# A mixture-of-experts routing stage rewritten: two picks by index, doubling sums, and one fp32 matrix of row numbers

### Which function is being tuned?

```python
logits = x_flat @ router_w.T + router_b              # 2048 tokens x 8 experts
probs = jax.nn.softmax(logits, axis=-1)
topk_w, topk_idx = jax.lax.top_k(probs, 2)
topk_w = topk_w / jnp.sum(topk_w, axis=-1, keepdims=True)
onehot = jax.nn.one_hot(topk_idx, 8)
coef = jnp.einsum('tk,tke->te', topk_w, onehot)
h = gelu(jnp.einsum('td,efd->tef', x_flat, w1) + b1[None])
y = jnp.einsum('tef,edf->ted', h, w2) + b2[None]
out = jnp.einsum('ted,te->td', y, coef)
```

### What does the change do?

The two experts of a token are picked one after the other: the largest logit, the lowest index among equals by a mark that falls with the index, and the same again with the first pick pushed far down. The weights come from the gap of the two logits. The running counts of 16 tiles are made in four doubling sums of whole tables, where 16 sums of 8 columns stood. The slot of each pick is the sum of pick times place. Tile and row of a slot come from rounding, where a comparison with 47 tile starts stood. One fp32 matrix holds the row numbers, where two fp32r matrices (46 columns each) held tile and partition; the 32 matmuls are therefore fp32 with 46 columns, where they were fp32r with 92. The router's bias is loaded in `ssm_output`, the zeros are made last on GpSimd, and `total` is multiplied ahead of `prefix`. The core of the diff:

```diff
@@ ssm_output
         def sp_start(sp):
-            sp.dma_start(rw[:, :, :], ...).then_inc(rw_loaded, 16)
+            sp.dma_start(rw[:, :, :], ...).then_inc(s.router_loaded, 16)
+            sp.dma_start(s.rb[:, :], d.router_b.rearrange("(a e) -> a e", a=1).to_broadcast([P, EXPERTS])) \
+                .then_inc(s.router_loaded, 16)
@@ route
-        at_tile = sb("at_tile", [P, 2 * TT, 2, SLOT_TILES], F32R)
-        in_row = sb("in_row", [P, 2 * TT, P], F32R)
+        in_row = sb("in_row", [P, 2 * TT, P])
-        slots_bank = ctx.enter_context(nc.psum_tensor("slots_bank", [P, 2, SLOT_TILES], F32))
+        slots_bank = ctx.enter_context(nc.psum_tensor("slots_bank", [P, SLOT_TILES], F32))
+        PARTS = [(0, 8), (8, 16), (16, 24), (24, 28), (28, 32)]
...
-            sp.dma_start(rb[:, :], ...).then_inc(loaded, 16)
...
         def _(pe):
-            nc.tensor.matmul(prefix_bank[:, :], earlier[:, :], flat, start=True, stop=True)
             nc.tensor.matmul(total_bank[:, :], ones[:, :], flat, start=True, stop=True).then_inc(counted, 1)
+            nc.tensor.matmul(prefix_bank[:, :], earlier[:, :], flat, start=True, stop=True).then_inc(counted, 1)
             pe.wait_ge(in_tile_ready, 1)
-            for a in range(2 * TT):
-                if a % 8 == 0:
-                    pe.wait_ge(in_row_ready, a // 8 + 1)
-                last = nc.tensor.matmul(slots_bank[:, :, :], in_row[:, a, :], at_tile[:, a, :, :], ...)
+            for n, (first, last) in enumerate(PARTS):
+                pe.wait_ge(in_row_ready, n + 1)
+                for a in range(first, last):
+                    product = nc.tensor.matmul(slots_bank[:, :], in_row[:, a, :], in_tile[:, a, :], ...)
...
         def _(dve):
+            def choose(i, among):
+                then(nc.vector.tensor_reduce(best[i][:, :], among, AX, ALU.max))
+                then(nc.vector.tensor_tensor(score[:, :, :], among, over(best[i][:, :], te), ALU.is_equal))
+                then(nc.vector.tensor_tensor(score[:, :, :], score[:, :, :], across(from_last[:, :], te), ALU.mult))
+                then(nc.vector.tensor_reduce(rank[:, :], score[:, :, :], AX, ALU.max))
+                then(nc.vector.tensor_tensor(pick[i][:, :, :], score[:, :, :], over(rank[:, :], te), ALU.is_equal))
...
-            nc.vector.tensor_tensor(before[:, :, :, :], across(L, tee), over(L, tee), ALU.is_gt)
-            then(nc.vector.tensor_tensor(same[:, :, :, :], across(L, tee), over(L, tee), ALU.is_equal))
-            then(nc.vector.tensor_tensor(same[:, :, :, :], same[:, :, :, :], lower ..., ALU.mult))
-            then(nc.vector.tensor_tensor(before[:, :, :, :], before[:, :, :, :], same[:, :, :, :], ALU.add))
-            then(nc.vector.tensor_reduce(place[:, :, :], before[:, :, :, :], AX, ALU.add))
-            nc.vector.tensor_scalar(chosen[:, :, :], place[:, :, :], 1.5, None, ALU.is_lt).then_inc(chosen_ready, 1)
+            choose(0, L)
+            then(nc.vector.scalar_tensor_tensor(others[:, :, :], pick[0][:, :, :], LOWEST, L, ALU.mult, ALU.add))
+            choose(1, others[:, :, :])
+            nc.vector.tensor_tensor(chosen[:, :, :], pick[0][:, :, :], pick[1][:, :, :], ALU.add).then_inc(chosen_ready, 1)
+            nc.vector.tensor_tensor(gap[:, :], best[1][:, :], best[0][:, :], ALU.subtract).then_inc(gap_known, 1)
...
-            for t in range(TT):
-                then(nc.vector.tensor_tensor(counts[:, t + 1, :], counts[:, t, :], total_bank[:, t * E:(t + 1) * E], ALU.add))
+            then(nc.vector.tensor_copy(a[:, PAD:, :], total_bank[:, :].rearrange("p (t e) -> p t e", e=E)))
+            for into, of, back in ((b, a, 1), (a, b, 2), (b, a, 4), (a, b, 8)):
+                then(nc.vector.tensor_tensor(into[:, PAD:, :], of[:, PAD:, :], of[:, PAD - back:PAD + TT - back, :], ALU.add))
...
-            for i, (away, pick) in enumerate(((FAR, ALU.min), (-FAR, ALU.max))):
-                ... six operations of 128x128
+            for i in range(2):
+                then(nc.vector.tensor_tensor(hit[i][:, :, :], pick[i][:, :, :], place[:, :, :], ALU.mult))
+            for i in range(2):
+                then(nc.vector.tensor_reduce(slot[:, :, i], hit[i][:, :, :], AX, ALU.add))
...
-            ... reached, tile_count, in_tile, at_tile[1], at_tile[0]: five operations of 128x1472 or 128x1504
+            then(nc.vector.tensor_scalar(tile[:, :], slots, 1.0 / P, -half, ALU.mult, ALU.add))
+            then(nc.vector.tensor_scalar(tile[:, :], tile[:, :], WHOLE, -WHOLE, ALU.add, ALU.add))
+            then(nc.vector.scalar_tensor_tensor(slots, tile[:, :], -float(P), slots, ALU.mult, ALU.add))
+            then(nc.vector.tensor_tensor(in_tile[:, :, :], over(tile[:, :], at), across(tile_index[:, :], at), ALU.is_equal))
+            nc.vector.tensor_tensor(in_tile[:, :, :], in_tile[:, :, :], over(number[:, :], at), ALU.mult).then_inc(in_tile_ready, 1)
+            for first, last in PARTS:
+                nc.vector.tensor_tensor(in_row[:, first:last, :], ..., ALU.is_equal).then_inc(in_row_ready, 1)
+            dve.wait_ge(exped, 1)
+            ... s.weight from gap: three operations of 128x16
             dve.wait_ge(slots_found, 1)
             then(nc.vector.tensor_scalar(empty[:, :], slots_bank[:, :], 0.0, None, ALU.is_equal))
-            then(nc.vector.tensor_scalar(read[:, :], slots_bank[:, 0, :], float(P), None, ALU.mult))
-            then(nc.vector.tensor_tensor(read[:, :], read[:, :], slots_bank[:, 1, :], ALU.add))
...
```

More of the change, by code:

```diff
@@ L1450, in ssm_output @@
         rw = ctx.enter_context(nc.sbuf_tensor("rw", [P, KD, EXPERTS], F32))
-        rw_loaded = ctx.enter_context(nc.semaphore("rw_loaded"))
         projected = ctx.enter_context(nc.semaphore("out_projected"))
@@ L1456, in sp_start @@
         def sp_start(sp):
-            sp.dma_start(rw[:, :, :], d.router_w_T.rearrange("(k p) e -> p k e", p=P)).then_inc(rw_loaded, 16)
+            sp.dma_start(rw[:, :, :], d.router_w_T.rearrange("(k p) e -> p k e", p=P)).then_inc(s.router_loaded, 16)
+            sp.dma_start(s.rb[:, :], d.router_b.rearrange("(a e) -> a e", a=1).to_broadcast([P, EXPERTS])) \
+                .then_inc(s.router_loaded, 16)
         def pool_start(pool):
@@ L1473, in pe_after @@
         def pe_after(pe, g):
-            pe.wait_ge(rw_loaded, 16)
+            pe.wait_ge(s.router_loaded, 32)
             for t in range(g * GT, (g + 1) * GT):
@@ L1517, in route @@
         E = EXPERTS
+        PAD = TT // 2
+        LOWEST = -3.0e38
+        WHOLE = 1.5 * 2.0 ** 23
+        PARTS = [(0, 8), (8, 16), (16, 24), (24, 28), (28, 32)]
         zeros = sb("zeros", [P, DIM])
-        rb = sb("rb", [P, E])
         earlier = sb("earlier", [P, P])
@@ L1524, in route @@
         block_index = sb("block_index", [P, BLOCKS])
+        from_last = sb("from_last", [P, E])
         logits = sb("logits", [P, TT, E])
[L1526 to L1529, removed]
+        others = sb("others", [P, TT, E])
+        score = sb("score", [P, TT, E])
+        rank = sb("rank", [P, TT])
+        best = [sb(f"best{i}", [P, TT]) for i in range(2)]
+        pick = [sb(f"pick{i}", [P, TT, E]) for i in range(2)]
+        hit = [sb(f"hit{i}", [P, TT, E]) for i in range(2)]
+        gap = sb("gap", [P, TT])
+        total = sb("total", [P, TT])
         chosen = sb("chosen", [P, TT, E])
-        total = sb("total", [P, TT])
-        counts = sb("counts", [P, TT + 1, E])
+        counts = [sb(f"counts{i}", [P, PAD + TT, E]) for i in range(2)]
         filled = sb("filled", [P, E, MAX_NB])
@@ L1540, in route @@
         place = sb("place", [P, TT, E])
-        masked = sb("masked", [P, TT, E])
-        hit = sb("hit", [P, TT, E])
         slot = sb("slot", [P, TT, 2])
-        tile_starts = sb("tile_starts", [P, SLOT_TILES + 1])
-        reached = sb("reached", [P, 2 * TT, SLOT_TILES + 1])
+        tile = sb("tile", [P, 2 * TT])
+        tile_index = sb("tile_index", [P, SLOT_TILES])
+        tile_starts = sb("tile_starts", [P, SLOT_TILES])
         in_tile = sb("in_tile", [P, 2 * TT, SLOT_TILES])
-        at_tile = sb("at_tile", [P, 2 * TT, 2, SLOT_TILES], F32R)
-        tile_count = sb("tile_count", [P, 2 * TT])
-        in_row = sb("in_row", [P, 2 * TT, P], F32R)
+        in_row = sb("in_row", [P, 2 * TT, P])
         row_index = sb("row_index", [P, P])
-        tile_number = sb("tile_number", [P, 2 * TT])
-        partition = sb("partition", [P, 1])
+        number = sb("number", [P, 2 * TT])
         empty_row = sb("empty_row", [P, 1])
@@ L1555, in route @@
         read = sb("read", [P, SLOT_TILES])
-        slots_bank = ctx.enter_context(nc.psum_tensor("slots_bank", [P, 2, SLOT_TILES], F32))
+        slots_bank = ctx.enter_context(nc.psum_tensor("slots_bank", [P, SLOT_TILES], F32))
         prefix_bank = ctx.enter_context(nc.psum_tensor("r_prefix", [P, TT * E], F32))
         total_bank = ctx.enter_context(nc.psum_tensor("r_total", [P, TT * E], F32))
-        loaded = sem("r_loaded")
         made = sem("r_made")
@@ L1564, in route @@
```

(146 more changed lines are left out.)

### What did one profiled run look like?

One profiled execution on the slowest core, in us unless ns is written; L12 is line 12 of the kernel. 1 busy time (PEld: TensorE's weight loads), 2 busy tenths in 40 slices (PEclk: granted clock), 3 DMA queues, 4 the chain that ended last, 5 costly groups with the idle time before them and its releaser, 6 DMA issues. The chain is left out here.

```text
span 2326.9 us, 65069 instructions
## 1 busy us (share of the span) xinstructions
PE 2122.3 (91%) x28676; PEld 1744.5 (75%) x28676; DVE 1439.7 (62%) x2624; ACT 1240.9 (53%) x1680; POOL 764.2 (33%) x566
## 2 busy tenths in 40 slices
PE   6999999999999999999999999697699986599993
PEld 4898889989989999999999998543133336599993
DVE  4655555555555555555555653546688875688885
ACT  2454555555555555555555555167799971355561
POOL 2223222222222222222222220000799961255551
PEclk8999999999999999999999999798799998699997
DMA  3111111111111111111111110214874422466663
GB/s 99 39 48 38 39 48 42 39 48 42 40 50 41 41 48 45 41 49 40 41 48 40 42 34 5 64 55 168 211 177 138 145 70 87 148 213 223 227 227 122
DMA packets 131138, 195.41 MB, mean 84 GB/s; under 512 B 18116, under 2 KB 109252, under 8 KB 130696
## 3 DMA queue, kind: packets, MB, share of 16 engines
q1 hardware_dynamic: 121832, 174.98, 25.0%
q0 software_dynamic: 4416, 12.06, 1.6%
q10 hardware_dynamic: 4608, 4.20, 0.5%
HBM read 159.61 MB, written 31.59 MB: 82 GB/s over the span
## 5 line engine op out<-in xcount | busy, mean ns | idle before, releaser
L540 DVE TENSOR_REDUCE max_part<-work 128x1 f32<-128x384 f32 (+1 forms) x1024 | 539.2, 570 | 246.1 <-PE work L668 222.7
L603 ACT ACTIVATE probs<-scores 128x1024 f32<-128x1024 f32 (+1 forms) x416 | 423.6, 1026 | 404.7 <-PE scores L693 389.8
L494 POOL TENSOR_TENSOR ctx_lo<-ctx_whole,ctx_hi 128x768 fp32r<-128x768 f32 (+1 forms) x128 | 232.1, 1813 | 1036.1 <-DVE ctx_hi L523 957.7
L535 DVE SCALAR_TENSOR_TENSOR keys_lo<-work,bk,keys_hi 128x384 fp32r<-128x384 f32 (+1 forms) x256 | 162.6, 635 | 263.8 <-ACT keys_hi L582 263.8
L1266 POOL TENSOR_TENSOR decay<-steps_in,xn 128x1024 f32<-128x1024 f32 x126 | 243.5, 1966 | 194.8 <-DMA steps_in<-scratch_results 177.6
L658 PE MATMUL work<-wv_hi,ctx_hi 128*128 128x256 f32 (+1 forms) x832 | 243.2, 292 | 2.1
L687 PE MATMUL scores<-q_hi,keys_hi 64*128 64x256 f32 (+1 forms) x1664 | 242.5, 283 | 0.0
L687 PE MATMUL scores<-q_hi,keys_lo 64*128 64x256 f32 (+1 forms) x1664 | 238.1, 277 | 0.0
L687 PE MATMUL scores<-q_lo,keys_hi 64*128 64x256 f32 (+1 forms) x1664 | 238.1, 277 | 0.0
L707 PE MATMUL acc<-probs,values 128*17 128x64 f32 x13312 | 230.5, 220 | 4.0 <-ACT probs L603 4.0
L658 PE MATMUL work<-wv_hi,ctx_lo 128*128 128x256 f32 (+1 forms) x832 | 233.8, 281 | 0.0
(11 more groups left out here) (234 smaller groups left out, 4615.4 us busy)
## 6 DMA issues: line engine op xcount, KB each, us to landing
xs<-in_w_T SPq DMA_DIRECT2D x46, 1024.0 KB
ctx_whole<-in_ctx_T SPq DMA_DIRECT2D x96, 384.0 KB, 3.2
steps_in<-scratch_results SPq DMA_DIRECT2D x256, 128.0 KB, 2.7
ctx_whole<-in_ctx_T SPq DMA_DIRECT2D x32, 449.0 KB, 3.4
scratch_results<-steps SPq DMA_DIRECT2D x16, 512.0 KB, 2.6
scratch_mixed<-mixed ACTq DMA_DIRECT2D x32, 128.0 KB, 1.7
scratch_z<-z SPq DMA_DIRECT2D x16, 256.0 KB, 3.7
zg<-scratch_z SPq DMA_DIRECT2D x16, 256.0 KB, 3.1
```

The lines of the kernel that those rows point to most:

```text
L494: nc.gpsimd.tensor_tensor(ctx_lo[c][:, :, 0:n], s.ctx_whole[c % 2][:, :, 0:n], ctx_hi[c][:, :, 0:n].bitcast(F32), ALU.subtract).then_inc(l ...
L535: nc.vector.scalar_tensor_tensor(keys_lo[par][:, m, start:start + n], bank[:, 0:n], s.bk[:, m:m + 1], keys_hi[par][:, m, start:start + n]. ...
L540: nc.vector.reduce_max(max_part[par][:, place(pair), c:c + 1], bank[:, 0:CHUNKS[c][1]], AX) \
L603: nc.scalar.activation(probs[slot][0:rows, :], scores[slot][0:rows, :], ACT.Exp, scale=1.0 / HD ** 0.5).then_inc(exp_done, 1)
```

### How fast was the old version?

| what | before |
|---|---|
| time, median of 3 runs | 2326.55 us (2326.25 to 2328.8) |
| profiled execution, its own time and span | 2328.61 us, span 2326.9 us |
| busy PE / DVE / ACT / POOL, share of the span | 91% / 62% / 53% / 33% |
| last `logits_bank` matmul ends, first `route` instruction starts | 1961.44 us, 1961.70 us |
| last VectorE instruction of `route` ends | 2000.55 us |
| gather issued, first matmul of `experts` starts | 2001.57 us, 2010.73 us |
| granted TensorE clock, 1962 to 2011 us | 0.50 |
| DMA traffic ahead of the gather is over by about | 1987 us |

### What happened to the run time?

The edit hardly moved the run time (-0.23%).

| what | before | after |
|---|---|---|
| median of 11 runs each | 2327.67 us (2325.5 to 2331.61) | 2322.43 us (2319.98 to 2327.05) |
| ratio after/before, 95% interval | | 0.9977 (0.9968 to 0.9986) |
| profiled execution, its time and span | 2328.61 us, 2326.9 us | 2322.43 us, 2320.7 us |
| last router matmul ends | 1961.44 us | 1960.72 us |
| first matmul of the experts starts | 2010.73 us | 2003.16 us |

The kernel is 5.2 us faster by the medians; the interval makes it 3.3 to 7.4 us. The routing is 6.85 us shorter.

A forecast was written before the change was run, and what follows sets the result against it. The prediction took a serial VectorE chain of about 39 us between the last router matmul and the gather as the bound. Saving 13.7 us there and losing 6.4 on the list nets 7.3: 2319.0 us, range 2315.0 to 2322.5.

The forecast's parts named there:

- VectorE starts sooner after the stage begins: Start of the routing's chain: with the bias loaded earlier, VectorE starts about 2.2 us sooner than at 1964.24.
- two picks by index, counting matmul first: From VectorE's start to the counts: 8.8 us become 5.4, thirteen 128x128 steps and a wait for totals; 3.4 saved.
- doubling sums in place of sixteen sums: Running counts on VectorE: sixteen sums took 3.10 us, five table-wide steps take 1.6; 1.5 us saved.
- slots, tiles and rows up to in_row: VectorE from the slots to in_row: 11.4 us become 5.3 with nine steps; 6.1 us saved.
- list matmuls in fp32: TensorE's 32 list matmuls: 64 passes at 0.21 us take 13.4 us where 7.03 were; 6.4 us lost.
- two steps less after the list: End of VectorE's chain: two steps of 0.24 us leave.
- a longer list would bring the clock back: TensorE during the list: if the longer stretch of matmuls brings the clock back half-way, 3 us more are gained.
- The strongest case for a slower kernel: List matmuls: a fp32 pass costs 0.4 us, 64 take 26 us, the time is 2332; slower given 0.02.
- stored rows and weights wouldn't bind: Before the experts: stored rows and first weights land by about 1987, ahead of the new end near 1993.
- what leaves the chain comes off the end one for one: Last router matmul to gather: time taken from the serial chain of about 39 us should shorten the kernel equally.

### Why was the prediction right?

The main cause of the outcome is a shorter serial chain on VectorE; the 32 matmuls that turn the slot list around ("the list"), now fp32, gave about half of that back. Up to the list the chain got 13.5 us shorter, the list 6.8 us longer, the end 0.5 us shorter, and the wait for the experts' first matmul 0.4 us longer. The routing, from the last router matmul to the experts' first matmul, went from 49.29 to 42.44 us, and the kernel from 2327.67 to 2322.43 us (ratio 0.9977, 0.9968 to 0.9986). The prediction gave 2319.0 us in a range of 2315.0 to 2322.5. The mechanism and nearly every term were right, but that the time lies inside the range, by 0.07 us, is luck: five of the eleven runs lie above it. That the kernel is faster by over 0.2% rests on the middle of the interval too, which goes from 0.14 to 0.32%.

Term by term, forecast against the two traces:

| term | forecast | measured |
|---|---|---|
| VectorE starts sooner after the stage begins | -2.2 us | -2.27 (2.54 to 0.27) |
| two picks by index, counting matmul first | -3.4 | -3.62 (8.82 to 5.20) |
| doubling sums in place of sixteen sums | -1.5 | -1.50 (3.13 to 1.63) |
| slots, tiles and rows up to in_row | -6.1 | -6.14 (11.43 to 5.29) |
| list matmuls in fp32 | +6.4 | +6.83 (8.43 to 15.26) |
| two steps less after the list | -0.5 | -0.49 (1.57 to 1.08) |
| wait from the routing's end to the experts' first matmul | 0 | +0.36 (10.18 to 10.54) |
| sum | -7.3 | -6.83 |

The sum leaves out 0.02 us of small differences between the rows. No VectorE edit was run alone; each of these terms is a difference of starts in two traces.

Why it could be read off so closely: each step of the routing waits for the one before it, so its cost is the distance between two starts, about 0.32 us for a table of 128x128 elements. Between its first step and the list VectorE idles only for the totals, 0.22 us before and 0.94 after. The number of steps and their sizes do the rest.

The first term is right in its size, but the prediction gave only a part of its cause. It put the 2.2 us down to the bias's transfer, which landed in time for a start at 1964.24 us. The same step of the kernel before also waits for all twelve constants that GpSimd makes, and the last was ready at 1963.90 us. With the bias loaded early and nothing else the start would have moved by 0.2 to 0.3 us (an estimate: from 1964.24 to 1963.90, less the 0.10 us that the step after the change takes to start behind its constant). The rest came because the changed kernel waits there for the first constant alone.

The price of the list was the uncertain term. The prediction took it from the router's fp32 matmuls, which move 8 columns where the list moves 46, and put a pass at 0.21 us. In the traces the passes start 0.213 us apart at the halved clock, the router's in the kernel before and the list's in the kernel after; the last pass ends later than that, which makes 13.86 us. That 46 columns would cost no more than 8 was assumed and not argued. The equal 0.213 us bears it out, and with both operands in fp32r the 32 passes took 6.99 us with 46 columns and 7.03 us with 92. That the passes and not VectorE set the pace is shown too: with the one matrix in fp32r alone, in_row was written at the same times and the step after the list still started 6.88 us sooner, in a kernel of 2315.27 us (ratio 0.9954, 0.9941 to 0.9968). The prediction has the passes take over the pace from the in_row steps; they had it already, for in the kernel before the 32 passes came at the same 0.213 us.

That it is the loading of 128 weight columns which sets the pass is only argued, from weight loads busy in 4.00 of 4.00 us. The Trainium skill ("TensorE: Matmul & The Clock Gate", LDWEIGHTS) puts such a load at the number of columns over 1.2 GHz, an estimate of 107 ns for 128 columns; the passes here came 213 ns apart at the halved clock, twice that, and 112 ns apart at the full one. The Trainium skill also says ("FP8 and Floating Point Precision", TensorE Precision Notes) that true fp32 makes four passes through the array; the traces here show two records for an fp32 matmul and one for fp32r, and the list took 13.86 us against 6.99, a ratio of 1.98. But two is not the price of fp32 at every size: in the run with 24 extra matmuls the two records of an extra fp32 matmul with 256 columns came 0.427 us apart at the halved clock, 0.853 us for the matmul, where the experts' fp32r matmuls with 256 columns came 0.213 us apart, a ratio of 4.

The prediction left open that a longer list would bring the clock back and save 3 us more. That didn't happen: the granted clock stayed at 0.50 through all 13.86 us. The clock is the other factor of the price: with 24 matmuls of no use put on TensorE ahead of the list, the clock began at 1.00 with passes 0.112 us apart, fell to 0.50 after 4.9 us, and the list took 9.24 us in all, in a kernel of 2316.62 us (ratio 0.9956, 0.9939 to 0.9973). With 18 of them TensorE idled 2.24 us ahead of the list, the clock fell 1 us into it, and the list took 12.94 us, in a kernel of 2320.32 us. The strongest case for a slower kernel, a pass of 0.4 us, didn't happen either: it was 0.213. That stored rows and weights wouldn't bind is shown as far as was tried: with a list 6.88 us shorter the experts' first matmul came 6.89 us sooner.

What the prediction missed is small. Of the 3.4 us between 2319.0 and 2322.43, 1.1 are the reference itself (2326.55 us in the runs known then, 2327.67 in all of them) and 0.25 the rounding of the sum. The routing gave 0.45 less than forecast: the list and the wait behind it cost 0.8 more, VectorE's steps 0.3 less. The other 1.6 us are gain of the routing that the medians don't show (5.24 of 6.85), and where they went isn't shown. In single profiles the part after the experts' first matmul took 316.17 us before and 317.54 after, and 316.60 to 317.33 in the kernels with one further edit. Whether the changed order of a token's two rows lengthens it, or executions merely differ by that much, stays open. In every kernel the gain by the ratio was below what the routing lost (5.4 us of 6.85 for the change, 7.4 of 7.79 with 18 extra matmuls, 10.2 of 10.62 with 24, 12.1 of 13.09 with two fp32r column sets, 10.7 of 13.74 with one fp32r matrix). What the routing lost lies inside the interval each time, the last one at its end. So the prediction's rule that what leaves the chain comes off the end one for one holds within these intervals and not more closely.

So the change is a gain with one part in it that loses. With everything kept but the matrix of row numbers put back into two fp32r column sets, the kernel took 2315.74 us (ratio 0.9948, 0.9934 to 0.9961): the one fp32 matrix saved 1.4 us of steps and cost 6.8 us of passes.

### What carries over to other kernels?

In a serial stage with one engine at a time, price a rewrite by counting steps and reading the distance between starts; here that came within 0.5 us of 7.3. When operands change type, count TensorE's records for one matmul of that type, and take the price of a record from matmuls with a like number of columns, at the clock granted in that very stage and not at the average of 0.96 for the kernel: fp32 cost twice as much as fp32r with 46 columns here, and four times as much with 256. A rewrite that shortens VectorE's work can lengthen TensorE's: ask what sets the wait after the step that was cut. And when a first step starts late, look for every wait in its code, for the trace names only the one that ended last.

### What did the runs show of the hardware?

- TensorE lost the full clock while it was busy. With 24 matmuls of no use ahead of the list, and TensorE busy without a break there and in the list, the granted clock was 1.00 for 4.9 us of the list and then fell to 0.50; the passes went from 0.112 to 0.213 us each. The extra matmuls, fp32 with 256 columns, had run at 1.00 for the 8.7 us before that. In the kernel after, 13.86 us of list matmuls that began at 0.50 stayed at 0.50.
- With 128 weight columns the records of short matmuls come at one distance. At a clock of 0.50 they started 0.213 us apart with 8 and 46 columns in fp32 and with 46 and 92 columns in fp32r. With 256 columns they started 0.427 us apart in fp32, at 0.50, and 0.213 us apart in fp32r.
- Work of no use on TensorE paid: those 24 matmuls, run while VectorE worked, made the list 4.62 us and the routing 3.77 us shorter than in the changed kernel, and the kernel took 2316.62 us where the changed one takes 2322.43 (ratios to before 0.9956 and 0.9977, whose intervals just overlap).
